# Five output chunks of half 0 moved beside the next image's conv1, with one order over the PSUM slots

### What is the reference?

```python
def _L0_conv_ref(x, w1, b1, w2, b2):            # instance_norm over (H, W)
    h = relu(conv1x1(instance_norm(x), w1, b1))
    return relu(conv1x1(instance_norm(h), w2, b2))

def _L1_conv_ref(x, attn_w1, attn_w2, refine_w, refine_b):
    p = mean(x, axis=(2, 3))
    a = sigmoid(leaky_relu(p @ attn_w1.T, 0.01) @ attn_w2.T)
    y = x * a[:, :, None, None]
    y = depthwise_conv3x3(y, refine_w) + refine_b[None, :, None, None]
    return leaky_relu(instance_norm(y), 0.01)

x = x + _L0_conv_ref(_gn(x), ...)               # _gn: group norm, 32 groups
x = x + _L1_conv_ref(_gn(x), ...)               # x after the first line is x1 below
```

### Which lines change?

For image 0 (not the last one) half 0's chunks 0 to 10 are put out beside the 3x3 of half 1, with a lag of four chunks from chunk 8 on; chunks 11 to 15 (`DELAYED`) are put out beside chunks 1, 3, 5, 7 and 9 of image 1's conv1, among half 1's outputs. `outputs(b)` lists the order of both halves' outputs, and a slot of `ps_conv` and the wait for its last reader go by the place in that list. `leaky_done` becomes one semaphore for each half. Half 1's outputs use two buffers of `fin_ring` and no longer three; the delayed ones use the other two. The stores and loads of the delayed chunks, and the loads of half 1's x1 for chunks 9 to 15, are issued from `conv1_streams`, behind the input load of the same turn; the inputs of conv1's chunks 2 and 3 are issued behind chunk 10's half-0 transfers. The last image keeps its order.

```diff
--- before.py
+++ after.py
@@ -174,7 +174,7 @@
         u_written = sem("u_written")
         u_summed = sem("u_summed")
         x_counted = sem("x_counted")
-        leaky_done = sem("leaky_done")
+        leaky_done = [sem(f"leaky_done{o}") for o in range(HALVES)]
         out_ready = [sem(f"out_ready{o}") for o in range(HALVES)]
         h_counted = sem("h_counted")
         h_chain = sem("h_chain")
@@ -211,10 +211,39 @@
             turns = BESIDE_CONV2 if beside_conv2(o, k) else WITHOUT_CONV2
             return turns[k % len(turns)]
 
-        def sloped_beside(k):
-
-            ready = lambda k: max(k - 3, 0) if k < 8 else k - 2 if k < 12 else k - 1
+
+
+        DURING = 11
+        DELAYED = {1 + 2 * (k - DURING): k for k in range(DURING, K)}
+
+        def sloped_beside(b, k):
+
+            if b < B - 1:
+                ready = lambda k: max(k - 3, 0) if k < 8 else k - 4
+            else:
+                ready = lambda k: max(k - 3, 0) if k < 8 else k - 2 if k < 12 else k - 1
             return list(range(ready(k - 1), ready(k)))
+
+        def outputs(b):
+
+            if b == B - 1:
+                return [(o, k) for o in range(HALVES) for k in range(K)]
+            order = [(0, k) for k in range(DURING)] + [(1, 0), (1, 1)]
+            for k in range(K):
+                if k in DELAYED:
+                    order.append((0, DELAYED[k]))
+                if k + 2 < K:
+                    order.append((1, k + 2))
+            return order
+
+        def output_slot(b, o, k):
+
+            return ps_conv[:, outputs(b).index((o, k)) % 2]
+
+        def output_before(b, o, k):
+
+            at = outputs(b).index((o, k))
+            return outputs(b)[at - 2] if at >= 2 else None
 
         def by_vector(b, k):
 
@@ -283,14 +312,14 @@
         def final_buffer(b, o, k):
 
 
-            def order(image, h):
-                return FIN if h == 0 else FIN[:-AFAR]
-
             def buffer(image, h, chunk):
+                if image < B - 1 and (h == 1 or chunk >= DURING):
+
+                    return FIN[2 * (1 - h) + chunk % 2]
                 if (image, h) == (B - 1, 1):
 
                     return X[chunk - K + len(X)] if chunk >= K - len(X) else (STAT + FIN)[chunk % 8]
-                return order(image, h)[chunk % len(order(image, h))]
+                return FIN[chunk % len(FIN)]
             use = {}
             for image in range(b + 1):
                 for h in range(HALVES if image < b else o + 1):
@@ -361,7 +390,7 @@
                 sp.wait_ge(spilled[k % 2], 32 * (b * (K // 2) + k // 2 + 1))
                 if comes_to_rows(b, k):
 
-                    sp.wait_ge(leaky_done, seq(b, 0, min(k + AFAR + 1, K - 1)))
+                    sp.wait_ge(leaky_done[0], by_vector(b, min(k + AFAR + 1, K - 1)))
                 elif b < B - 1:
                     n, use = final_buffer(b, 0, k)
                     sp.wait_ge(out_stored[n], 16 * use)
@@ -395,20 +424,17 @@
                 if last:
                     for k in range(K - len(X), K):
                         load_second_half(b, k)
-                for k in range(K):
-                    if k == K - 2 and not last:
-
-                        sp.wait_ge(tap_added, taps_before(b, 1, K - 1) + 1)
-                        for n in range(2, 4):
-                            load_x_conv1(b + 1, n)
+                for k in range(K if last else DURING):
                     store_first_half(b, k)
-                    if k >= 1 and k - 1 + len(FIN) < K:
+                    if k >= 1 and k - 1 + len(FIN) < (K if last else DURING + 1):
                         load_final(b, k - 1 + len(FIN))
                     if k >= AFAR + 1 and comes_to_rows(b, k - AFAR - 1):
                         load_second_half(b, k - AFAR - 1)
                 if not last:
-                    for k in range(K - AFAR - 1, K):
-                        load_second_half(b, k)
+
+                    sp.wait_ge(tap_added, taps_before(b, 1, K - 1) + 1)
+                    for n in range(2, 4):
+                        load_x_conv1(b + 1, n)
 
             def conv1_streams(b):
 
@@ -419,6 +445,16 @@
                         load_x_conv1(b, k + 4)
                     elif k + 4 - K < 2:
                         load_x_conv2(b, k + 4 - K)
+                    if k - 2 in DELAYED:
+
+                        behind = DELAYED[k - 2]
+                        store_first_half(b - 1, behind)
+                        if behind + 1 < K:
+                            load_final(b - 1, behind + 1)
+                        load_second_half(b - 1, behind - AFAR - 1)
+                        if behind == K - 1:
+                            for n in range(K - AFAR - 1, K):
+                                load_second_half(b - 1, n)
 
             for k in range(K):
                 sp.dma_start(first_x[:, :, k * CP:(k + 1) * CP], dram_chunk(xv, 0, k)
@@ -787,27 +823,28 @@
                     multiply_taps(b, 1, k)
                     if k >= 3:
                         u_squares(b, 1, k - 3)
-                    for ready in sloped_beside(k):
+                    for ready in sloped_beside(b, k):
                         write_leaky_psum(b, 0, ready)
                 u_squares(b, 1, K - 3)
                 u_squares(b, 1, K - 2)
+                if b < B - 1:
+                    u_squares(b, 1, K - 1)
+                    write_h(b + 1, 0, 0)
+                    return
                 write_leaky_psum(b, 0, K - 2)
                 u_squares(b, 1, K - 1)
-                if b < B - 1:
-                    write_h(b + 1, 0, 0)
                 write_leaky_psum(b, 0, K - 1)
 
             def write_leaky_psum(b, o, k):
                 if k == 0:
                     act.wait_ge(u_chain, after(U_STEPS, b * HALVES + o, "shift"))
 
-                if k >= 2:
-                    act.wait_ge(out_ready[o], by_vector(b, k - 2))
-                elif o == 1:
-                    act.wait_ge(out_ready[0], by_vector(b, K - 2 + k))
-                nc.scalar.activation(grid(ps_conv[:, k % 2]), rows(o, k * ROWS, ROWS),
+                before = output_before(b, o, k)
+                if before is not None:
+                    act.wait_ge(out_ready[before[0]], by_vector(b, before[1]))
+                nc.scalar.activation(grid(output_slot(b, o, k)), rows(o, k * ROWS, ROWS),
                                      ACT.Prelu, bias=out_shift[:, o:o + 1],
-                                     scale=out_scale[:, o:o + 1], alpha=SLOPE).then_inc(leaky_done, 1)
+                                     scale=out_scale[:, o:o + 1], alpha=SLOPE).then_inc(leaky_done[o], 1)
 
             def last_final_phase():
                 for k in range(K):
@@ -820,7 +857,7 @@
                 act.wait_ge(conv1_done, half(b, k, 1 if b == 0 else o))
                 if b > 0:
 
-                    act.wait_ge(leaky_done, seq(b - 1, o, min(k + 1, K - 1)))
+                    act.wait_ge(leaky_done[o], by_vector(b - 1, min(k + 1, K - 1)))
                 if b > 0 and o == 0 and k >= AFAR:
 
                     act.wait_ge(out_ready[1], by_vector(b - 1, k - AFAR))
@@ -836,6 +873,8 @@
 
                     for o in range(1 if k == 0 else 0, HALVES):
                         write_h(b + 1, k, o)
+                    if k in DELAYED:
+                        write_leaky_psum(b, 0, DELAYED[k])
                     if k + AHEAD < K:
                         write_leaky_psum(b, 1, k + AHEAD)
                     store_second_half(b, k)
@@ -1116,20 +1155,22 @@
                 scale_steps(b, 0)
 
                 for k in range(3, K):
-                    for ready in sloped_beside(k):
+                    for ready in sloped_beside(b, k):
                         write_out(b, 0, ready)
                     write_u(b, 1, k)
-                write_out(b, 0, K - 2)
+                if last:
+                    write_out(b, 0, K - 2)
                 u_steps(b, 1)
                 scale_steps(b, 1)
-                write_out(b, 0, K - 1)
-                if not last:
+                if last:
+                    write_out(b, 0, K - 1)
+                else:
                     pivot_steps(b + 1)
 
             def write_out(b, o, k):
                 n, use = final_buffer(b, o, k)
 
-                dve.wait_ge(leaky_done, seq(b, o, k))
+                dve.wait_ge(leaky_done[o], by_vector(b, k))
                 if o == 0:
                     dve.wait_ge(fin_loaded[n], 16 * sum(final_buffer(image, 0, i)[0] == n
                                                         for image in range(b + 1)
@@ -1140,7 +1181,7 @@
                     x1 = x1_again(b, k)
                     if use > 1:
                         dve.wait_ge(out_stored[n], 16 * (use - 1))
-                V.scalar_tensor_tensor(out=grid(final_buffers[n]), in0=grid(ps_conv[:, k % 2]),
+                V.scalar_tensor_tensor(out=grid(final_buffers[n]), in0=grid(output_slot(b, o, k)),
```

(2 more changed lines are left out.)

### What does the profiler show before the change?

How to read it: one execution, slowest core, us unless ns; L and a number is a source line. 1 busy time by engine, 2 the same in 40 slices (tenths; PEclk the granted TensorE clock), 3 DMA queues, 4 the chain that set the end, 5 groups by cost and what they waited for, 6 DMA issues and landing times.

```text
span 898.4 us, 6239 instructions; the slowest of 8 cores (888.8 to 898.4 us)
## 1 busy us (share of the span) xinstructions
PE 712.4 (79%) x1632; PEld 306.4 (34%) x1632; DVE 673.0 (75%) x943; ACT 562.2 (63%) x648; POOL 453.5 (50%) x212
## 2 busy tenths in 40 slices
PE   0006999968999998797789799969999999887720
PEld 0003444424444443333334344423444434332300
DVE  3673896735999999888887355535999998788886
ACT  0001223214899997789886245417999986788976
POOL 0000000003999998888860000007999987888830
PEclk9999999989999999999989899989999998999965
DMA  8992675204999999028999967608888865049879
GB/s 219 327 331 87 201 221 158 75 0 139 237 237 253 242 236 248 0 94 254 262 284 286 280 223 220 225 29 251 236 247 240 236 187 187 5 160 297 267 248 333
DMA packets 132580, 185.64 MB, mean 207 GB/s; under 512 B 5376, under 2 KB 99136, under 8 KB 132544
## 3 DMA queue, kind: packets, MB, share of 16 engines
q1 hardware_dynamic: 128640, 176.18, 67.5%
q10 hardware_dynamic: 3904, 9.06, 2.8%
HBM read 118.11 MB, written 67.11 MB: 206 GB/s over the span
## 4 chain that ended last, share of the span: by engine, by line
PE 51%; ACT 13%; DVE 11%; POOL 9%; DMA 6%; issue 5%; SPq 4%; DVEq 0%; ACTq 0%; POOLq 0%
PE ps_conv L571 23%; PE ps_dw L537 16%; POOL stat_ring L491 8%; PE ps_conv L537 6%; PE ps_dw L591 5%; ACT stat_ring L754 5%; SPq L424 4%; ACT ps_conv L808 4%; DVE ps_dw L990 3%; DMA body<-in_x 3%; ACT unused L701 2%; DMA out<-fin_ring 2%; DVE ps_dw L974 2%; DMA x_ring<-in_x 1%; POOL fin_ring L491 1%
## 5 line engine op out<-in xcount | busy, mean ns | idle before, releaser
L591 PE MATMUL ps_dw<-body,diag 128*128 128x512 f32 x544 | 254.2, 612 | 35.8 <-DVE body L984 35.1
L754 ACT ACTIVATE stat_ring<-body,taps 128x1024 f32<-128x1024 f32 x192 | 211.3, 1138 | 56.3 <-POOL stat_ring L491 28.8
L571 PE MATMUL ps_conv<-body,w_s 128*128 128x512 f32 x512 | 231.1, 602 | 18.1 <-DVE w_s L934 13.9
L491 POOL TENSOR_TENSOR stat_ring<-stat_ring 128x1024 f32<-128x1024 f32 x90 | 212.6, 2365 | 32.1 <-ACT stat_ring L754 25.1
L491 POOL TENSOR_TENSOR fin_ring<-fin_ring,stat_ring 128x1024 f32<-128x1024 f32 x66 | 155.9, 2369 | 27.5 <-ACT stat_ring L754 22.3
L990 DVE SCALAR_TENSOR_TENSOR ps_dw<-body,taps,ps_dw 128x1024 f32<-128x1024 f32 x124 | 159.9, 1290 | 4.4
L591 PEld LDWEIGHTS ps_dw<-body,diag 128*128 128x128 f32 x544 | 102.8, 194 | 176.4 <-issue 174.1
L571 PEld LDWEIGHTS ps_conv<-body,w_s 128*128 128x128 f32 x512 | 95.6, 190 | 146.3 <-issue 117.4
L1151 DVE BATCH_NORM_STATS2 h_stats<-body 128x6 f32<-128x512 f32 x128 | 80.4, 683 | 73.2 <-ACT body L828 73.1
L828 ACT ACTIVATE body<-ps_dw,bias 128x1024 f32<-128x1024 f32 x48 | 52.7, 1115 | 99.8 <-PE ps_dw L537 99.6
L947 DVE SCALAR_TENSOR_TENSOR body<-ps_conv,neg_beta,x_ring 128x1024 f32<-128x1024 f32 x64 | 79.6, 1283 | 33.0 <-PE ps_conv L571 32.0
(11 more groups left out here) (143 smaller groups left out, 609.4 us busy)
## 6 DMA issues: line engine op xcount, KB each, us to landing
x_ring<-in_x SPq DMA_DIRECT2D x40, 1024.0 KB, 9.0
x_dram<-body SPq DMA_DIRECT2D x64, 512.0 KB, 5.5
stat_ring<-in_x SPq DMA_DIRECT2D x24, 1024.0 KB, 6.6
out<-fin_ring SPq DMA_DIRECT2D x36, 512.0 KB, 4.2
fin_ring<-x_dram SPq DMA_DIRECT2D x33, 512.0 KB, 6.4
body<-in_x SPq DMA_DIRECT2D x16, 1024.0 KB, 25.4
body<-x_dram SPq DMA_DIRECT2D x27, 512.0 KB, 7.4
out<-fin_ring ACTq DMA_DIRECT2D x16, 512.0 KB, 5.8
```

The source lines that it names most:

```text
L491: nc.gpsimd.tensor_tensor(part, part, product, ALU.add).then_inc(tap_summed, 1)
L571: mm = pe.matmul(ps[:, n * BANK:(n + 1) * BANK], w2_s[:, i, o * P:(o + 1) * P], rows(i, k * ROWS + 1 + n * BROWS, BROWS), start=i == 0, st ...
L591: mm = pe.matmul(ps[:, n * BANK:(n + 1) * BANK], diag[:, o, m], rows(o, k * ROWS + 1 + dy + n * BROWS, BROWS, 1 + dx), start=m == 0, stop= ...
L754: nc.scalar.activation(grid(tap_part(o, k) if m == 0 else product_buffers[product_buffer[n]]), rows(o, k * ROWS + 1 + dy, ROWS, 1 + dx), A ...
```

### How fast was the old version?

| what | value |
|---|---|
| time, median of 3 runs | 904.28 us (901.2 to 907.85) |
| profiled execution: its time | 900.09 us |
| its span, slowest core (all cores) | 898.4 us (888.8 to 898.4) |
| TensorE, VectorE, ScalarE, GpSimd busy | 712.4, 673.0, 562.2, 453.5 us |
| TensorE, share of the chain that ended last | 51% |
| moved by DMA, mean | 185.64 MB, 207 GB/s |

### What was expected?

Bounds: the ScalarE, VectorE and GpSimd chain in half 1's 3x3, then TensorE in conv1, broken by one input wait. Terms -3.3 - 9.5 + 2 = -10.8 us, taken as -10, gave 894 us, range 888 to 901.

### Did it help?

Change in run time: +1.1%.

The changed kernel takes 911.47 us (median of 12 runs, 907.7 to 917.86) against 902.84 us for the kernel before on the same chip (12 runs): a ratio of 1.011, 95% interval 1.0089 to 1.0132. It is slower by 1.1%, where 1.1% less was forecast. In some runs the cores of one die show a lower granted clock and take some per cent longer; ratios, and the times given from here on, are of the runs without this.

The account below looks back on a forecast made before the run.

Parts of the forecast that it names:

- the stage before conv1 would be 3.3 us shorter: Image 0's half-1 3x3: three fewer half-0 outputs, ScalarE passes of about 1.1 us each, start conv1 3.3 us earlier.
- the pause of TensorE for the input of conv1's fifth chunk would go: Conv1's start, image 1: no half-0 store holds up SyncE's queue, so the fifth chunk's input load goes out earlier.
- an unbroken conv1 ends 9.5 us earlier on core 2: Conv1 of image 1: without the input wait it ends at 577.2 and not 586.7, slower clock included.
- the two gains: Half 1's 3x3 and conv1: 3.3 us from an earlier conv1 start, 9.5 us from an unbroken conv1.
- the 12.8 of the sum: The 3.3 us before conv1 and 9.5 us within it, added for one core before the 2 us backlog.
- 10 us for all cores: Whole kernel: -10.8 us on this core taken as -10, since other cores wait less and one may become slowest.
- the term against the gains: Conv1: the moved loads and stores cause some backlog, mostly hidden, taken as 2 us.
- inputs are loaded four chunks ahead: Conv1: this lead of 27 us was to keep most of the backlog hidden, leaving 2 us.
- five of the moved transfers on each four chunks: Conv1: these 0.5 MB transfers lift DMA from 0.70, at 234 GB/s, to about 1.
- VectorE and ScalarE have room in conv1: Conv1: they are busy 11.0 and 9.4 us of 20, so they can take the moved work.
- The way named to the other side: Conv1's middle: full DMA queues deliver inputs late, 2 us in each of six chunk pairs, 906 us; no separate chance given.

### Why was the prediction wrong?

The main cause of the measured loss is that the delayed half-0 outputs' x1 loads are asked for only when they are needed, and that VectorE's wait for them is then handed on through ScalarE's order to the stores of half 1, which have two buffers and no longer three: VectorE stood 25.6 us on these loads and 25.9 us on stores (mean of the cores), and TensorE 12.4 us behind it. The stretch from the last u of image 0 to conv2's first matmul of image 1 (the conv1 step) took 133.5 us in the mean of the cores, against 120.8 before. With the delayed chunks' loads and stores issued earlier and nothing else it took 122.8 us, and the kernel 899.86 us; with a third buffer for half 1 alone 125.3 us and 901.89 us; with both 118.9 us and 898.13 us, against 901.65 us for the kernel before in the same session. Engine work and bytes are the same in all four. Either repair alone brings back most, 10.7 and 8.2 of 12.7 us, so the loss is the two together, not their sum.

A smaller part is a third kind of transfer that the change moved, the last seven loads of half 1's x1. With both repairs three cores still took 121.9 to 123.6 us, each with one pause of TensorE of 2.87 to 4.12 us behind such a load.

Point by point:

- That the stage before conv1 would be 3.3 us shorter, by three ScalarE passes of 1.1 us that leave the chain, was right in kind and somewhat high: 87.28 us became 84.46, 2.8 us less, on every core within 0.1 us.
- That the pause of TensorE for the input of conv1's fifth chunk would go was right too: TensorE waited for that input 3.5 us in the mean of the cores before (5.5 on core 2), and in the changed kernel on no core. That an unbroken conv1 ends 9.5 us earlier on core 2 was right as a bound: 124.8 less 9.5 is 115.3 us for the step, and with both repairs the best core took 115.9. But core 2 had waited longest. From the mean of 120.8 there was room for 5 us only, so that with no backlog at all the two gains were worth some 8 us in the mean of the cores, and not the 12.8 of the sum; taking 10 us for all cores because the others wait less valued this too little.
- The step that failed is the term against the gains, 2 us of backlog, and with it its reason, that inputs are loaded four chunks ahead and most stays hidden. That lead belongs to the inputs of conv1, and they were indeed never late. The moved transfers have no such lead. The load of delayed chunk 12 was issued at 496.99 us on core 2, VectorE was ready at 498.3 and stood for 11.96 us. Against the prediction's own unbroken 115.3 us, core 2 took 139.0: the term measured 23.7 us and was taken as 2. Of these, 15.5 us are pauses of TensorE, and 7.6 us are the four groups of 16 matmuls behind the longer ones, which took 9.97, 8.77, 8.80 and 8.50 us in place of 7.11 at a granted clock that had fallen. In the mean of the cores, against the kernel with both repairs, it is 14.6 us.
- That five of the moved transfers on each four chunks lift the DMA share from 0.70 to about 1 was a miscount: a store and two loads go out on every second chunk from chunk 3 on, which is six on four, and a store and three loads on chunk 11. Worked out in the same way, six of 0.5 MB in 27 us are an estimate of 111 GB/s on top of 234, a share just above 1. The same bytes went by with both repairs, so this is not what cost most of the time.
- That VectorE and ScalarE have room in conv1, 11.0 and 9.4 us busy of 20, was true and beside the point. Both work in program order, so it is not their busy time that counts but what their next instruction waits for. With the store put ahead of ScalarE's waiting pass, and nothing else, the step fell from 133.5 to 128.6 us and the kernel took 904.58 us.
- The cut from three to two buffers for half 1, which stands in the diff, was not costed at all. In the kernel before, two buffers alone made the conv1 step 2.3 us longer; beside the delayed outputs the third buffer is worth 8.2 us with their late loads, and 3.9 us when these are asked for earlier.
- The way named to the other side, full queues that cost 2 us in each pair of chunks and a time of 906 us, came near in time (911.47 us was measured) but named the wrong wait: late inputs, on which TensorE stood on no core. With both repairs the same bytes moved at a DMA share of 1.00 for 60 us, beside a TensorE that was never idle there.

The Trainium skill, in DMA: Bandwidth & Descriptors, section "Issuing engines are not separate DMA queues", says that transfers started by different engines run on the same 16 DMA engines and interleave. The trace agrees: half 1's stores, which ScalarE issues, landed in 5.8 us (median, core 2, 470 to 590 us; 6.3 over all cores) before the change and in 9.4 us (8.0 over all cores) after it, though only SyncE's transfers were added there. A buffer count that was right for the first figure had to be asked again for the second.

### What carries over to other kernels?

When work is moved into a stage where another engine is the limit, ask not only whether the engines and the queues have room, but how far ahead each of its transfers is asked for, and behind which waits in the issuing engine's order the next store stands. A load issued when its reader is ready costs its whole landing time, 12 us here, however idle the reader is. A ring that loses a buffer in the same edit takes away slack that would have hidden much of this. And every transfer that moves has to be asked this, also those of another half: here the half-1 loads were left when the half-0 ones had been repaired.

### What did the runs show of the hardware?

- A short pause of TensorE can cost more than its length. In the changed kernel, core 2, behind a pause of 4.27 us the next 16 matmuls took 9.97 us against 7.11 undisturbed, behind pauses of 2.67 to 3.64 us 8.50 to 8.80. Pauses of 1.30 and 2.80 us earlier in the same conv1 cost nothing behind them (7.11 and 7.13 us), so the length of the pause alone does not tell. The granted clock was 0.66 from 510 to 520 us, and 0.50 from 514 to 519 us, the lower of its two levels (1.2 and not 2.4 GHz); from 531 to 553 us it was 1.00.
- The same 512 KB x1 load to `fin_ring` landed in 12.6 us (median, core 2, 470 to 590 us; 11.9 over all cores) when it was issued in a burst right behind a 1 MB input and a store, and in 7.7 us and 7.1 us (8.6 and 7.3 over all cores) in the two kernels that issued most of them 2.5 to 8.7 us behind the last input, at the same number of bytes. One that went right behind an input there, with both repairs, took 12.75 us. How much of this is the order alone is not separated.
